# A two-layer convolution and state-space kernel: the order of GpSimd's work within a step

## What was changed

GpSimd's operations stay the same; their order within a step is changed. The next tile's parameters and mask products come first, then gate and normalization of the tile before, then the edge corrections. `params(g.back(-1))` waits for `t1` of the same tile as `gated(z)`, and `spread(g.back(-1))` for TensorE's having read the present masks.

```diff
                 if g and known(g) == 0:
                     params(g)
                     spread(g)
+                if g and known(g) != NT - 1:
+                    params(g.back(-1))
+                    spread(g.back(-1))
                 if z:
                     gated(z)
+                    normed(z)
                 if n:
                     correct(n)
-                if g and known(g) != NT - 1:
-                    params(g.back(-1))
-                if z:
-                    normed(z)
-                if g and known(g) != NT - 1:
-                    spread(g.back(-1))
```

## What the kernel has to compute

```python
o = silu(depthwise3x3(lin1(x)))
s = tokens(o) @ fc_in                       # 32 features
for direction in (forward, backward):       # one mamba2 each
    z, xBC, dt = split(s @ W_in)
    xs, Bm, Cm = silu(causal_conv(xBC))
    h = exp(dt * -exp(A_log)) * h + dt * xs * Bm      # scan over the tokens
    y = (Cm . h + D * xs) * silu(z)                   # gate
    y = y * rsqrt(mean(y * y) + 1e-5) * norm_w        # normalization
    out += y @ W_out
o = batchnorm(out @ fc_out)
g = sigmoid(conv4(o));  return g * x + x
```

## Where the time went without the edit

| what | value |
|---|---|
| median of 3 runs | 7627.49 us (7619.47 to 7647.61) |
| profiled execution | 7619.06 us, span 7617.3 us, granted clock 0.928 |
| busy over the whole span | PE 83%, DVE 72%, ACT 47%, POOL 40% |
| busy in the window 4100 to 4400 us | DVE 280.43, PE 273.32, POOL 195.94, ACT 161.20 of 300 us |
| starts of the gate's first operation (L703) | 4110.00, 4128.34, 4146.22, 4164.31 us |
| ScalarE's square (L836) in that stretch | 0.63 us |
| idle of GpSimd before L703, over 256 steps | 648.2 us, ended by DVE L1110 |
| idle of GpSimd before L670 in 1600 to 7000 us | 1045.8 us, 1044.2 of it ended by the tile's load |

### Profiler output for the unedited kernel

One profiled execution on the slowest core, in us unless ns is written; L12 is line 12 of the kernel. 1 busy time (PEld: TensorE's weight loads), 2 busy tenths in 40 slices (PEclk: granted clock), 3 DMA queues, 4 the chain that ended last, 5 costly groups with the idle time before them and its releaser, 6 DMA issues.

```text
span 7617.3 us, 209317 instructions
## 1 busy us (share of the span) xinstructions
PE 6334.0 (83%) x70276; PEld 3660.3 (48%) x70276; DVE 5449.0 (72%) x9962; ACT 3609.7 (47%) x5378; POOL 3082.4 (40%) x4127
## 2 busy tenths in 40 slices
PE   7888888867699699868969987896997888799666
PEld 3444444423355455545545554554554555466322
DVE  4444444446699789969969986996998799677533
ACT  4444444422355455545545544553554455344355
POOL 0000000001366466646646655664664566466100
PEclk9999999988899899989989988997998899899888
DMA  7777777766455455535545544553554455455799
GB/s 259 300 299 299 301 301 300 299 201 168 111 146 144 106 143 145 146 104 146 141 103 149 143 129 115 145 145 100 150 145 117 127 144 146 132 165 166 277 426 415
DMA packets 818324, 1427.39 MB, mean 187 GB/s; under 512 B 87385, under 2 KB 517177, under 8 KB 759481
## 3 DMA queue, kind: packets, MB, share of 16 engines
q1 hardware_dynamic: 817976, 1423.42, 59.2%
HBM read 865.31 MB, written 557.85 MB: 187 GB/s over the span
## 4 chain that ended last, share of the span: by engine, by line
PE 21%; DMA 17%; DVE 15%; issue 13%; SPq 5%; POOL 5%; ACT 1%; DVEq 1%; POOLq 1%; ACTq 0%
DMA arena<-in_x 12%; DVE arena L1003 4%; DMA result<-arena 3%; PE bank L1396 3%; PE bank L1418 2%; POOL rs L711 2%; DVE arena L1083 2%; PE bank L1340 1%; PE bank L1348 1%; DMA arena<-y_spill 1%; PE bank L1403 1%; SPq L512 1%; DVE arena L973 1%; PE bank L1326 1%; POOL arena L713 1%
## 5 line engine op out<-in xcount | busy, mean ns | idle before, releaser
L1003 DVE SCALAR_TENSOR_TENSOR arena<-arena,dww 128x512 f32<-128x512 f32 x1792 | 1657.4, 976 | 11.2 <-ACT arena L795 11.2
L1246 PE MATMUL bank<-arena 32*128 32x512 f16 x15360 | 881.7, 375 | 169.1 <-DVE arena L949 147.0
L803 ACT ACTIVATE arena<-arena,dwb 128x512 f32<-128x512 f32 x256 | 184.8, 722 | 1182.7 <-DVE arena L1008 1182.7
L1246 PEld LDWEIGHTS bank<-arena 32*128 32x128 f16 x15360 | 380.4, 91 | 666.4 <-issue 293.9
L703 POOL TENSOR_TENSOR arena<-arena 128x512 f32<-128x512 f32 x256 | 402.5, 1572 | 648.2 <-DVE arena L1110 648.2
L949 DVE TENSOR_SCALAR arena<-bank 128x512 f32<-128x512 f32 x512 | 329.1, 685 | 467.6 <-PE bank L1246 467.6
L659 POOL MEMSET arena<- 128x780 f32 x2 | 1.5, 747 | 1558.5 <-SPq L506 1558.5
L1098 DVE SCALAR_TENSOR_TENSOR arena<-arena,bank 64x64 f32<-64x64 f32 x2048 | 571.0, 279 | 74.3 <-PE bank L1387 13.6
L670 POOL TENSOR_TENSOR arena<-arena,edges 128x8 f32<-128x8 f32 x512 | 181.6, 378 | 1064.4 <-DMA arena<-in_x 1062.7
L763 ACT ACTIVATE arena<-bank 128x512 f32<-128x512 f32 x512 | 276.5, 592 | 681.4 <-PE bank L1246 681.4
L697 POOL TENSOR_TENSOR arena<-mask_le_h,par_hf 128x512 f16<-128x512 f16 x512 | 545.1, 1085 | 13.2 <-PE bank L1378 11.0
(11 more groups left out here) (210 smaller groups left out, 13700.5 us busy)
## 6 DMA issues: line engine op xcount, KB each, us to landing
stack_spill<-arena SPq DMA_DIRECT2D x256, 1024.0 KB, 4.0
arena<-stack_spill SPq DMA_DIRECT2D x257, 512.0 KB, 8.1
arena<-s_spill SPq DMA_DIRECT2D x1024, 128.0 KB
arena<-stack_spill SPq DMA_DIRECT2D x514, 192.0 KB, 7.0
arena<-y_spill SPq DMA_DIRECT2D x72, 1024.0 KB, 9.7
arena<-center_spill SPq DMA_DIRECT2D x257, 256.0 KB, 8.3
arena<-in_x SPq DMA_DIRECT2D x257, 256.0 KB, 8.8
arena<-in_x_planes SPq DMA_DIRECT2D x128, 512.0 KB, 4.2
```

The lines of the kernel that those rows point to most:

```text
L1003: dve.scalar_tensor_tensor(rows(acc_odd) if j == 7 else sum_j, block_source(u, j), dww[:, j:j + 1], sum_j, ALU.mult, ALU.add).then_inc(dw_ ...
L1246: ins = mm(bank[r][:], tw[g, j * TG:j * TG + 4 * MB], xx[g, bs, XB + COFF[j]:XB + COFF[j] + W], start=n == 0, stop=n == len(work) - 1)
```

## A guess before measuring

VectorE, 280 of 300 us busy, was taken to bound the 18.1 us step. A net +2.0 us in 224 full steps (450 us) plus some 60 us from 32 tail steps gave 8130 us, range 7960 to 8330.

## On the chip

The kernel after takes 8786.01 us (8780.76 to 8790.92) against 7633.96 us before (7619.47 to 7647.61, one execution more than in the table above): ratio 1.15, 95% interval 1.1479 to 1.152. The forecast was 8130 us, at most 8330. The direction was right, the size was not.

The account below looks back on a forecast made before the run.

Parts of the forecast that it names:

- 5.3 us: GpSimd, between `t1` and the gate: time from the first parameter copy to the end of the mask products, 5.3 us.
- about 8.8 us: Full step, `t1` to `norm`: parameters, mask products, two gate operations, square and handovers take about 8.8 us, against 5.85 before.
- 3.0: VectorE ahead of `norm`: it waits 3.0 us longer per step, because the gate comes later.
- What comes back: End of VectorE's step: two border copies shortened from 1.08 to 0.22 us return up to 1.7 us, on average nearer 1.0.
- +2.0 us: Net cost expected in each of 224 full steps, longer wait less what comes back: +2.0 us, 450 us in all.
- The tail steps: The 32 steps without the convolution side have less to fill the delay: 2 to 3 us each, some 60 us.
- Moving the corrections last costs nothing: Edge corrections at the end of GpSimd's step: no cost, because they are read a step later.

## Looking back

### Why the prediction had the direction right and the size wrong

**The main cause.** The gate waits on GpSimd behind parameters and mask products. Between the end of `t1` and VectorE's reduction for the normalization, a full step took 5.75 us before and 10.21 us after, while VectorE had 3.9 us of its own work to fill it in the step read (before, the same work took the whole interval, because the taps were stretched beside the gate). With the parameters put back right behind the gate and the mask products behind the normalization, the corrections still last, the kernel took 7410.4 us instead of 8786.0: 1376 us hang on their place. The forecast had this mechanism and the engine that would wait.

**The first step that failed: "5.3 us" for parameters and mask products, and so "about 8.8 us" from `t1` to the reduction.** The forecast took the 5.3 us from a stretch where VectorE was idle. After the change the four parameter copies and their handovers run beside VectorE's five convolution taps and take 2.80 us instead of 1.28 (4126.23 to 4129.03); the gate starts 7.17 us after `t1`, and the interval was 10.47 us in that step. Over all full steps the reduction starts 4.5 us later than before, not 3.0. The same copies took 1.21 us in the last batch after the change (7709.38 to 7710.59), which has no taps. With the mask products alone ahead of the gate the same four copies ran in full steps where VectorE was idle, and took 1.19 us (4135.91 to 4137.10); over that whole run the first copy took 199 ns on average, against 402 ns after the change. That the taps are what slows them is read from these overlaps; no run took the taps away.

**The step that was missing: TensorE's clock.** VectorE's late reduction holds back its mixes (L1081, the last vector work that the layer's linear product waits for), and these the linear product; TensorE stood without work for 5.1 us in the step read, and came back at a granted clock of 0.50, at 1.2 GHz. The two matrix products of the linear product took 2.07 us instead of 1.13, and a group of 16 products behind them (L1394) took 2.36 us instead of 1.90. With 20 unused products in the gap the kernel took 8411.0 us, 375 us less. That is still above the forecast's upper bound of 8330 us, so the clock alone does not explain the miss. The Trainium skill, "TensorE: Matmul & The Clock Gate", Part 1, says that an idle TensorE is gated to 1.2 GHz and returns to 2.4 GHz after sustained work. The trace agrees: the granted clock is 0.50 behind the gap and 1.00 in the busy stretch before it.

**What comes back: forecast 1 us per step, on average,** because the mask products leave VectorE's border copies. The shorter copies were there (0.22 us), and with the clock held the second part of the step, from the reduction to the next `t1`, shrank by 1.48 us, from 12.73 to 11.25. As the change stands the clock ate it: 13.04 us. The net per full step is +4.77 us instead of +2.0. By these means the longer delay accounts for about 320 of the 656 us that the forecast fell short, and the missing return for about 280; the tail steps make up most of the rest.

**The tail steps, without the convolution side, forecast at 2 to 3 us each** (for 32 of them that is 64 to 96 us, where the sum says some 60), lost 4.27 us each: they have no taps to cover the delay, only `value` and one statistic for VectorE to do meanwhile.

**"Moving the corrections last costs nothing"** was right that it does no harm, and missed that it gains. With the corrections last and nothing ahead of the gate the kernel took 7410.4 us against 7631.2, 3% less: the correction had waited for the tile's load ahead of the normalization, and so pushed the mask products onto VectorE's border copies, 1.08 us for one copy where it now takes 0.22. Taken alone this part of the change is worth 221 us; the loss from the other part hides it.

**Which of the two delays it.** With the mask products alone ahead of the gate the kernel took 8692.1 us, with the parameters alone 7621.7 us (the other operations in both behind it, corrections ahead of the normalization). So the mask products are the larger part, and the costs do not add. With the parameters alone the gate starts 2.9 us after `t1`, and that is nearly covered, as the taps then take 3.40 us instead of 5.42. With the masks alone it starts 5.9 us after `t1`, with both 7.2 us, and neither is covered. The masks run beside the taps when they stand alone, and behind them when the parameters come first. I had expected 7550 to 7800 us of the masks alone, by the same error as above: I priced them at their undisturbed 4 us, where they took 5.56.

### What to carry to other kernels

An engine with 60% idle time can still hold the most critical operation of the step: ahead of it, on that engine, there is room only for as much as the waiting engine can fill with work of its own: here a delay of 2.9 us cost nothing, and one of 5.9 us over 1000 us in all. Price moved operations by rows in which the other engines do what they will do at the new place, not by rows from a quiet stretch. When a change opens a gap of some microseconds on TensorE, read the granted clock behind the gap, and try the parts of a reordering one by one, since a gain may be hidden beside a loss.

### What the runs showed of the hardware

VectorE's taps before the change, beside the two gate operations, and GpSimd's parameter copies after it, in the last batch without taps (the first copy, and what follows the last):

```profile
4109.84 5.42 DVE L1003 SCALAR_TENSOR_TENSOR arena<-arena,dww 128x512 f32<-128x512 f32 x5
```

```profile
7709.38 0.20 POOL L681 COPY arena<-arena 128x16 f32<-128x16 f32 x1 [6.95 <-DVE arena L1108]
...
7710.59 2.04 POOL L697 TENSOR_TENSOR arena<-mask_le_h,par_hf 128x512 f16<-128x512 f16 x2 [0.18 <-POOL arena L688]
```

- VectorE's taps (scalar_tensor_tensor on 128x512 f32, all in the on-chip memory) and GpSimd's operations slow each other in both directions. Five taps take 3.39 us beside small copies, 5.42 beside the two gate operations, 6.53 beside the mask products; the masks take 4.09 us with VectorE idle and 5.56 beside the taps. The Trainium skill, "SBUF — State Buffer", section "Who interferes with whom", says that a VectorE instruction with two SBUF inputs contends with a GpSimd instruction that reads SBUF, and that the ports they share are an exclusive lock. The trace agrees that they slow each other. If they never overlapped, taps and masks would take an estimated 3.39 + 4.09 = 7.5 us together; both were done within 6.5 us of the start of the taps. They came nearer to exclusion than to a free overlap, which would be some 4.5 us (0.4 us to the start of the masks, and their 4.09), without reaching it.
- The largest factor was that of the small operations: the four parameter copies and their handovers went from 1.21 us without taps to 2.80 us beside them.
- A gap of about 5 us on TensorE brought the granted clock from 1.00 to 0.50, after one of 3.28 us (masks alone ahead of the gate, 4114.78 to 4118.06) it was 0.65 over the next 3 us, and with the gap down to 0.83 us the two products of the linear product took 1.10 us, as before the change (1.13).
